# Which quarters of the partitions each of two DMA queues loads

### What is the reference?

```python
h = jnp.maximum(_layernorm(x, axis=-1), 0.0)
Wh = h @ W.T
s1 = Wh @ a1
s2 = Wh @ a2
e = jax.nn.leaky_relu(s1[:, None] + s2[None, :], negative_slope=0.2)
e = jnp.where(adj == 0, -1e9, e)
attention = jax.nn.softmax(e, axis=1)
x = x + attention @ Wh
```

### What was edited?

SyncE's queue loads quarters 0 and 3, in this order, and ScalarE's 2 and 1. This holds for `adj` and for the first load of `x`, which use the same two names. The number and size of the loads, the buffers, and all waits stay.

```diff
-        LOWER, UPPER = (0, 1), (2, 3)
+        LOWER, UPPER = (0, 3), (2, 1)
```

### What did one profiled run look like?

The page is one execution under the profiler, slowest core; times in us unless marked ns, Lnnn a source line. Parts: engine busy times, 40 slices in busy tenths (PEclk is TensorE's granted clock), DMA queues, the critical chain, the costliest instruction groups (busy, mean ns, idle before and its releaser), DMA issues.

```text
span 1061.0 us, 24588 instructions
## 1 busy us (share of the span) xinstructions
PE 978.1 (92%) x8541; PEld 850.6 (80%) x8541; DVE 872.9 (82%) x1020; ACT 594.6 (56%) x623; POOL 167.1 (16%) x229
## 2 busy tenths in 40 slices
PE   1766489999999999999999999999999999999995
PEld 1646368888888888888888888888888888888884
DVE  3858889888979889899888888888899888888850
ACT  0531565566665656656566665665656655666561
POOL 3581301110101101111111100111111111101121
PEclk9878699999999999999999999999999999999998
DMA  9304799999999999999999999999999999999920
GB/s 239 81 1 108 173 292 317 306 299 298 317 281 312 312 306 296 299 294 303 308 309 299 297 306 295 302 299 303 289 289 300 308 305 290 288 300 301 297 73 17
DMA packets 167619, 281.39 MB, mean 265 GB/s; under 512 B 17968, under 2 KB 34480, under 8 KB 167600
## 3 DMA queue, kind: packets, MB, share of 16 engines
q10 hardware_dynamic: 92416, 144.74, 49.9%
q1 hardware_dynamic: 75152, 136.41, 45.3%
q0 software_dynamic: 32, 0.00, 0.0%
HBM read 276.89 MB, written 4.19 MB: 265 GB/s over the span
## 4 chain that ended last, share of the span: by engine, by line
issue 76%; POOL 6%; DVE 1%; DMA 1%; POOLq 1%; SPq 0%; DVEq 0%
POOL shared L396 2%; POOL shared L407 2%; POOL shared L399 2%; DMA adj_sb<-in_adj_dram 1%; DVE edge L822 1%; POOL shared L403 0%; POOL shared L410 0%; POOLq L440 0%; POOLq L398 0%; POOLq L401 0%; POOLq L402 0%; POOLq L409 0%; DVE turned L845 0%; DVE rs L867 0%; POOLq L405 0%
## 5 line engine op out<-in xcount | busy, mean ns | idle before, releaser
L1072 PE MATMUL acc<-w,masks 128*128 128x258 f16 x8192 | 922.0, 274 | 31.5 <-issue 19.4
L1072 PEld LDWEIGHTS acc<-w,masks 128*128 128x128 fp8e5 x8192 | 800.1, 98 | 153.4 <-issue 29.3
L822 DVE SCALAR_TENSOR_TENSOR edge<-s2row,s_now,adj_sb 128x2048 fp8e4<-128x2048 f32 x256 | 590.7, 2308 | 3.7 <-issue 3.7
L486 ACT ACTIVATE masks<-turned,mask_bias 128x2048 int16<-128x2048 fp8e5 x256 | 508.9, 1988 | 0.0
L845 DVE STREAM_TRANSPOSE turned<-edge 128x512 f32<-128x512 f32 x256 | 179.3, 701 | 111.8 <-DMA adj_sb<-in_adj_dram 98.8
L484 ACT ACTIVATE act_carrier<-mask_bias 128x1 f32<-128x1 f32 x256 | 51.9, 203 | 358.5 <-PE acc L1072 323.9
L396 POOL TENSOR_TENSOR shared<-shared 128x258 f32<-128x258 f32 x32 | 20.6, 645 | 638.1 <-DVE shared L851 638.1
L851 DVE SCALAR_TENSOR_TENSOR shared<-acc,ab,shared 128x258 f32<-128x258 f32 x64 | 30.2, 472 | 26.3 <-ACT shared L496 26.3
L399 POOL TENSOR_TENSOR shared<-mean,fm 128x256 f32<-128x256 f32 x32 | 19.7, 614 | 171.7 <-DVE fm L865 171.7
L496 ACT ACTIVATE shared<-acc,ab 128x258 f32<-128x258 f32 x64 | 29.3, 457 | 11.8 <-PE acc L1072 11.8
L1028 PE MATMUL s2row<-w,turned 128*128 128x131 f32 x128 | 21.9, 340 | 13.5 <-ACT wh L459 13.5
(11 more groups left out here) (113 smaller groups left out, 194.5 us busy)
## 6 DMA issues: line engine op xcount, KB each, us to landing
adj_sb<-in_adj_dram SPq DMA_DIRECT2D x512, 256.0 KB, 7.5
adj_sb<-in_adj_dram ACTq DMA_DIRECT2D x512, 256.0 KB, 8.7
shared<-in_x_dram ACTq DMA_DIRECT2D x32, 128.0 KB, 9.2
out_dram<-shared ACTq DMA_DIRECT2D x32, 128.0 KB, 8.6
w<-in_x_dram ACTq DMA_DIRECT2D x16, 128.0 KB, 6.9
w<-in_x_dram SPq DMA_DIRECT2D x16, 128.0 KB, 6.8
w<-in_L_gnn_W_dram SPq DMA_DIRECT2D x1, 64.0 KB, 2.9
a_sb<-in_L_gnn_a_dram POOLq DMA_DIRECT2D x1, 1.0 KB, 5.8
```

What stands on the lines that cost most here:

```text
L486: nc.scalar.activation(masks[i % NB].rearrange("p (b k i) -> p b k i", k=4, i=P), turned[gl][:].bitcast(E5)[:, s * ST * P:(s + 1) * ST * P ...
L822: nc.vector.scalar_tensor_tensor(out=edge[slot][:], in0=s2_all, scalar=s1_now[gl][:, slot:slot + 1], in1=adj_sb[slot][:].bitcast(U32), op0 ...
L1072: last = nc.tensor.matmul(acc[:, 2 * gl + m, 0:2 * F1], mask_of[:, t, 1 - m], w16[:, s * ST + t, m, :, :], start=(s == 0 and t == 0), stop ...
```

### How long did it take before?

| what | value |
|---|---|
| time, median of 3 runs | 1061.92 us (1058.06 to 1067.06) |
| the profiled execution's own time | 1062.93 us |
| its span | 1061.0 us |
| PE, DVE, ACT busy | 92%, 82%, 56% of the span |
| moved by DMA | 281.39 MB, mean 265 GB/s |
| SyncE's queue (q1) | 136.41 MB, 45.3% of 16 engines |
| ScalarE's queue (q10) | 144.74 MB, 49.9% of 16 engines |

### Faster or slower?

Run time went up by 13.1%.

| kernel | median | runs |
|---|---|---|
| before | 1061.92 us | 1058.06 to 1067.06 |
| after | 1202.35 us | 1199.80 to 1218.03 |

The ratio is 1.131, with a 95% interval of 1.119 to 1.142: 13% slower. The execution that was profiled after the change is the longest of the three, 1218.03 us; its span is 1216.0 us, 155 us more than the 1061.0 us before.

What follows compares the result with a forecast made beforehand. After 160 us, TensorE and the loads were taken to keep pace at 3.6 us a unit. A third of the bytes at 205 GB/s, the rest at 350, gives 284: 850 us become 898, about 1110 us in all, range 1055 to 1190.

Steps and rivals of the forecast that it cites:

- a slower DMA reaches the end soon: After the first 160 us: loads and TensorE both take about 3.6 us a unit, so slower loads soon lengthen the kernel.
- a packet takes longer when only one half of the partitions is written: Kernel start: 350 GB/s with both queues on separate halves, 203 and 207 with one alone, at the same DMA share.
- The share of the bytes that move at the rate of one half: Steady loads: estimated a third at 205 GB/s, rest at 350, giving 284 GB/s; today's 302 is 0.22.
- The range to 1190 us: Whole kernel: predicted time 1110 us, range 1055 to 1190; slower was given 0.67.
- After, they are on opposite halves only while in step: Both queues' loads: ScalarE's land later, 8.7 against 7.5 us, so the queues will meet on a half at times.
- The strongest way to the other side: Whole kernel: TensorE still sets the end and the time stays at 1062 us; within 1% was given 0.27.
- queues that stay in step: Both load queues: they keep to opposite halves, so time stays at 1062 us; within 1% was given 0.27.
- a rate of 205 that belongs to the queue: Loads: 205 GB/s limits one queue, not one half, so time stays at 1062 us; within 1% was given 0.27.

### Why the prediction had the cause right and the size wrong

The main cause: with the change each queue writes both halves of the partitions (0 to 63 and 64 to 127) in turn, where it had kept to one, so that packets meet on a half; and a half takes in about 205 GB/s where both take 350. The loads fell from about 301 to 255 GB/s in the steady part, at the same DMA share of 1.07, and the kernel went from 1061.92 to 1202.35 us. That the partitions which a queue writes are the cause is shown: with the change's columns but the old partitions the kernel took 1057.95 us; with the old columns but the change's partitions 1197.36 us. That it is the meeting on a half that makes the packets slow is argued, from the rates of one half, of both, and of shared halves (203, 352 and 255 GB/s); no single packet was followed. Nor is it only a matter of two queues: with the change's quarters SyncE's queue, alone in the start (20 to 23 us), moved 319 GB/s in one execution but 237 to 249 in three others, with loads on both halves in turn.

Point by point:

- That loads and TensorE keep pace, so that "a slower DMA reaches the end soon": right. Before, TensorE waited 8.2 us for VectorE in the steady part; after, 119.9 us, and VectorE waited 245.7 us for the loads in place of 93.8. With 44% of the matmuls left out, the kernel after still took 1208.00 us, so the loads alone were the limit. The kernel before, with the same cut, took 1010.67 us (982.63 to 1069.05): by the median the loads had about 5% to spare, with much scatter.
- That a packet takes longer when only one half of the partitions is written: right. In the start of the kernel before, both queues on separate halves moved 352 GB/s (11 to 15 us) and SyncE's alone on one half 203 (17 to 23 us). After the change SyncE's queue, alone but with loads on both halves, moved 317, and never less than 237 in the other executions: so the 203 was not the limit of one queue. Nor were fewer transfer engines at work: the DMA share was 1.07 at 203 GB/s as well. The Trainium skill, "SBUF — State Buffer", section "Door 1: The DMA port swizzle", says that bit 6 of the partition number picks one of two sets of eight ports. The trace agrees, with 203 against 317 GB/s. The same page of the Trainium skill, section "Can I just issue two DMAs to hit both halves?", gives two loads on the two halves only 6% over one. In this trace two queues on two halves moved 352 against 203 GB/s, 73% more, and the measurement decides.
- The share of the bytes that move at the rate of one half, 205 GB/s, while the rest moves at the 350 of both, put at a third ("I estimate a third, which gives 284 GB/s, and 850 us become 898: about 1110 us"): this is the step that failed. No row gave the third. The steady part ran at 255 GB/s, which in the same sum is a share of 0.53: (1/255 - 1/350) / (1/205 - 1/350). With it the 850 us of the steady part become 850 x 302 / 255 = 1007 us, 157 us more, and the profiled execution's span was 155 us longer. The range to 1190 us was too short with it. A smaller slip: a third gives 283 GB/s, and with the 302 of before 850 us become 906, so the sum itself comes to about 1118 us. The share is a fit and no count of packets that meet: the same sum gives the kernel before 0.22, though its queues never share a half.
- "After, they are on opposite halves only while in step": this is what the small share came from, and it was too hopeful. With ScalarE's quarters in the other order, which puts queues in step on the same half, the kernel took 1213.94 us, no more than the scatter away from 1202.35; so the order of the loads decides little. Nor did the queues start in step: between 11 and 15 us of the profiled execution after the change, by a count over the packet records that takes 64 packets of 2 KB for one load, 54% of SyncE's packets start while the other queue's load is on the same half. They moved 315 GB/s there, and another kernel with the same first loads 258, both under the 352 of separate halves.
- What the change could give back, a queue alone that reaches both halves, was not in the sum. In the profiled execution of the change it is there (317 against 203 GB/s in the start, so the first loads end about 2.5 us earlier), and it is worth nothing, as the first unit is formed at 80.9 us in place of 81.2 whatever the loads do.
- The strongest way to the other side was queues that stay in step, or a rate of 205 that belongs to the queue. The first did not come about: by the counts, 54% of SyncE's packets met the other queue's half in that start, and 35% of all packets between 400 and 1000 us. The second is ruled out by the same 317 GB/s.

Open: how packets meet within and between loads, and so why the share comes out near a half in either order. A count over the packet records put 35% of the packets on a half in use by the other queue's load in the kernel with the change, and 62% with ScalarE's order reversed, at nearly the same rate; the rate therefore does not follow from which whole loads of the two queues overlap. That consecutive loads of one queue also meet would fit the 237 to 249 GB/s of SyncE's queue alone, and was not tested.

### What carries over to other kernels?

Where two DMA queues load one buffer at the same time, give each its own half of the partitions, 0 to 63 and 64 to 127, for the whole run: here this was worth 13%, with the same bytes, packets and instructions. Do not count on two queues staying on opposite halves by the order of their loads; in the sum above about half of the bytes went at the rate of one half, 0.53 with the change and 0.47 with ScalarE's quarters in the other order (263 GB/s). A DMA share that stays full while GB/s fall says that packets take longer, so look at where they are written before looking at how many there are.

### What did the runs show of the hardware that was not expected?

- Queues that share the halves scatter from one execution to the next: 1167 to 1236 us for two kernels that write the partitions as the change does, where the kernel before ran from 1056.55 to 1072.05 us on the same chip. The first loads of the change ran at 315 GB/s in one execution, and the same first loads at 258 in another. With 44% of its matmuls left out the kernel before ran from 983 to 1069 us; that TensorE's pace otherwise covers such scatter fits this, but one of seven executions of the full kernel before on that chip took 1171.91 us, without a trace.
- One queue alone is slow as well when it visits both halves in turn: 237 to 249 GB/s in three of four executions, 319 in the fourth, where two queues that kept to a half each moved 352.
- TensorE's clock followed its gaps: 1.00 granted while it had none, 0.95 on average with one wait of a few us a pair, 0.80 with 44% of the matmuls left out. Each of the lower two is a mean of stretches at 2.4 GHz (1.00) and 1.2 GHz (0.50): after a wait of 4.75 us the window from 448 to 452 us shows 0.50, and from 456 to 468 us it is 1.00 again. No cost in time was seen: the kernel with the 0.80 took 1208.00 us beside 1202.35.
